# A decoder's token layers: the FFN's inner factors on VectorE, its rounding and the cross sums' normalisation on ScalarE, the batch loop unrolled

**Profiler page.** How to read it: one execution, slowest core, us unless ns; L and a number is a source line. 1 busy time by engine, 2 the same in 40 slices (tenths; PEclk the granted TensorE clock), 3 DMA queues, 4 the chain that set the end, 5 groups by cost and what they waited for, 6 DMA issues and landing times. The chain is left out here.

```text
span 1680.6 us, 22476 instructions
## 1 busy us (share of the span) xinstructions
PE 1340.9 (80%) x6745; PEld 599.7 (36%) x6758; DVE 1322.6 (79%) x2185; ACT 900.4 (54%) x1004; POOL 400.2 (24%) x377
## 2 busy tenths in 40 slices
PE   5773869999999989999999879887677777876632
PEld 3442422222222222222222146655555555554412
DVE  4566559899899989999999166679868986887566
ACT  2443356677677767777767711267325732672270
POOL 1111000000000000000010044345645564646246
PEclk9887779999999999999999989998989898979756
DMA  4579353221111111111210240220040000000000
GB/s 169 211 263 312 100 173 86 53 53 53 51 45 50 50 39 44 50 48 48 59 38 19 63 136 1 58 79 1 31 106 26 0 30 30 26 1 0 26 0 25
DMA packets 98495, 111.38 MB, mean 66 GB/s; under 512 B 33672, under 2 KB 77128, under 8 KB 97864
## 3 DMA queue, kind: packets, MB, share of 16 engines
q1 hardware_dynamic: 95816, 101.56, 20.4%
q0 software_dynamic: 2560, 8.39, 1.4%
HBM read 65.20 MB, written 36.04 MB: 60 GB/s over the span
## 5 line engine op out<-in xcount | busy, mean ns | idle before, releaser
L866 DVE TENSOR_REDUCE halves<-self_for_max 128x1 f32<-128x512 f32 x960 | 614.7, 685 | 27.9 <-PE self_for_max L782 21.2
L924 ACT ACTIVATE self_probs<-self_scores 128x1024 f32<-128x1024 f32 x512 | 496.1, 1021 | 204.0 <-PE self_scores L798 203.9
L818 PE MATMUL self_acc<-self_probs,self_v 128*32 128x512 f32 x2048 | 280.0, 612 | 2.4 <-issue 1.8
L1169 PE MATMUL tok_y_ps<-tok_vo,tok_pT 128*128 128x256 f32 (+1 forms) x640 | 161.3, 412 | 30.7 <-DVE tok_rp L1443 28.8
L1169 PEld LDWEIGHTS tok_y_ps<-tok_vo,tok_pT 128*128 128x128 f32 (+1 forms) x640 | 132.4, 210 | 62.9 <-DVE tok_rp L1443 26.2
L1125 PE MATMUL tok_s_ps<-tok_qk,tok_rT 128*128 128x462 f32 (+1 forms) x384 | 142.9, 523 | 5.4 <-DVE tok_e L1467 3.3
L851 POOL TENSOR_TENSOR x<-x,proj_b 128x2048 f32<-128x2048 f32 x1 | 4.5, 4514 | 595.3 <-DMA x<-in_x 595.3
L798 PE MATMUL self_scores<-self_q,self_k 112*128 112x512 bf16 x512 | 134.0, 382 | 1.6 <-DMA self_q<-self_max_rows_t 1.0
L1285 ACT COPY tok_pT<-tok_t_ps 128x512 f32<-128x512 f32 (+1 forms) x96 | 46.3, 514 | 147.8 <-PE tok_t_ps L1154 146.9
L1154 PE MATMUL tok_t_ps<-ident,tok_e 128*128 128x128 f32 x320 | 56.6, 320 | 84.5 <-POOL tok_e L1371 56.3
L782 PE MATMUL self_for_max<-self_k,self_q 48*128 48x512 bf16 x512 | 100.3, 388 | 13.0 <-DVE halves L866 13.0
(11 more groups left out here) (157 smaller groups left out, 1921.6 us busy)
## 6 DMA issues: line engine op xcount, KB each, us to landing
parts<-qkv_part SPq DMA_DIRECT2D x48, 256.0 KB, 4.2
qkv_swapped<-qkv_plain POOLq DMA_DIRECT2D x32, 256.0 KB, 3.2
self_q<-parts SPq DMA_DIRECT2D x96, 64.0 KB, 2.6
self_k<-parts SPq DMA_DIRECT2D x96, 64.0 KB, 2.4
cross_qk<-qkv_plain SPq DMA_DIRECT2D x8, 616.0 KB, 3.4
cross_rows<-qkv_swapped SPq DMA_DIRECT2D x8, 616.0 KB
tok_qk<-cross_qk SPq DMA_DIRECT2D x4, 1232.0 KB, 5.4
tok_vo<-cross_rows SPq DMA_DIRECT2D x4, 1152.0 KB, 8.4
```

Of the source, the lines that this page charges most:

```text
L818: mm = nc.tensor.matmul(acc[VW * h:VW * (h + 1)], value_columns(gl, tile, h), probs[:, step % 4, h], start=(tile == 0), stop=(tile == 7), ...
L866: nc.vector.tensor_reduce(halves[:, half, at, keys:keys + 1], for_max[:, (MAXIMA * gl + m) % 3], AX.X, ALU.max).then_inc(max_taken, 1)
L924: nc.scalar.activation(probs[:, step % 4, 2 * pair:2 * pair + 2], scores[:, pair], ACT.Exp, scale=float(D) ** -0.5).then_inc(exp_done, 1)
L1169: mm = nc.tensor.matmul(y_ps[:], pT[rows, k % 2, j], vo[rows, j], start=(j == 0), stop=(j == JT - 1))
```

**Starting point.**

| what | us |
|---|---|
| median of three runs (1686.98 to 1689.0) | 1687.66 |
| the profiled execution, its time / its span | 1682.38 / 1680.6 |
| busy in the span: TensorE / VectorE / ScalarE / GpSimd | 1340.9 / 1322.6 / 900.4 / 400.2 |
| from 1300 to 1350 us (steps 2 to 4 of batch 2), of 50: TensorE / VectorE / ScalarE / GpSimd | 37.31 / 45.37 / 35.33 / 28.43 |
| from 1350 to 1400 us (steps 5 and 6), of 50: the same | 33.88 / 39.00 / 12.23 / 30.65 |
| start of GpSimd's softmax product, steps 3, 4, 5, 6, 7 of batch 2 | 1324.67, 1343.71, 1360.44, 1380.74, 1400.55 |
| GpSimd, one quarter times the factors (mean of 16) | 4.67 |
| VectorE, one quarter rounded (mean of 16) | 2.154 |

**Computes.**

```python
x = _layernorm(x + self_attention(x, 16 heads of 16, rotary))
x = _layernorm(x + cross_attention(x, ctx_768))     # 16 heads, 77 context rows
x = _layernorm(x + ffn(x))

def _layernorm(x, axis=-1, eps=1e-05):
    m = jnp.mean(x, axis=axis, keepdims=True)
    v = jnp.var(x, axis=axis, keepdims=True)
    return (x - m) / jnp.sqrt(v + eps)

def act_quant(x):
    scale = 127.0 / jnp.clip(jnp.max(jnp.abs(x), axis=-1, keepdims=True), 1e-05)
    return jnp.clip(jnp.round(x * scale), -128, 127) / scale

def _L0_ffn_ref(x, w1, conv_w, conv_b, w2):          # 256 -> 1024 -> 256
    h = bit_linear(x, w1)                            # act_quant(x) times ternary weights
    h = depthwise_conv1d(h.transpose(0, 2, 1), conv_w, conv_b)   # 3 taps over the tokens
    h = jax.nn.silu(h.transpose(0, 2, 1))
    return bit_linear(h, w2)
```

**Modification.** GpSimd no longer multiplies the hidden quarters by the factors; VectorE does (`scale_hidden`), and ScalarE rounds them with two instructions in place of VectorE's one (`round_hidden`). The cross sums are normalised on ScalarE as x times rstd plus a shift that GpSimd computes; ScalarE also takes MAGIC off the quantised tokens, from a buffer that is now double. Two tiny VectorE instructions of the token scales are folded away. The output normalisations of a batch move to step 0 of the next body, a batch's first softmax sum moves into the output loop of the body before, and the loop over bodies 1 and 2 is written out.

```diff
--- before.py
+++ after.py
@@ -995,11 +995,14 @@
         pT = sb("pT", [P, 2, JT, P])
         cmax = sb("cmax", [P, 2, H])
         csum = sb("csum", [P, 2, H])
-        xq = sb("xq", [P, C])
+        xq = sb("xq", [P, 2, C])
         xi = sb("xi", [P, KT, C], BF16)
         x_amax = sb("x_amax", [P, KT])
         x_scale = sb("x_scale", [P, KT])
         x_dq = sb("x_dq", [P, KT])
+        x_shift = sb("x_shift", [P, KT])
+        minus_magic = sb("minus_magic", [P, 1])
+        plus_magic = sb("plus_magic", [P, 1])
 
         rf = sb("rf", [P, KT, C])
         xiT = sb("xiT", [P, CC, L], BF16)
@@ -1024,10 +1027,10 @@
 
         names = """sums_in inverted inverse_stored pool_consts dve_consts heads_in attn_out x_in xb_done y1_done
             qk_in vo_in rT_done rT_taken rb_done s_done cmax_done s_taken e_done csum_done inv_done pn_done
-            pt_done pT_taken proj_done pv_done y2_done amax_done clip_done recip_done scale_done dq_done
+            pt_done pT_taken proj_done pv_done y2_done amax_done scale_done dq_done x_shifted
             xq_magic xi_done xiT_done xiT_taken xrow_done rows_in rf_done
             h_done hs_done c1_done side_done c2_done c3_done g_done size_done gmax_done gT_done g_amax_done g_clip g_recip
-            g_scaled grow_done grows_in u_done gi_done out_done y3_done seen stored""".split()
+            g_scaled grow_done grows_in u_done u_magic gi_done out_done y3_done seen stored""".split()
         names += [f"{stream}_{what}" for stream in ("p", "x", "f") for what in ("stats", "aggr", "var", "rstd", "norm")]
         s = {name: sem(name) for name in names}
         stats = {stream: sb(f"{stream}_stats", [P, 2, 6]) for stream in ("p", "x", "f")}
@@ -1046,7 +1049,7 @@
 
             body(-1, True, False, False)
             body(0, True, True, False)
-            with engine.Fori(1, NB - 1) as b:
+            for b in range(1, NB - 1):
                 body(b, True, True, True)
             body(NB - 1, False, True, True)
             body(NB, False, False, True)
@@ -1306,6 +1309,22 @@
                 wait(act, "gmax_done", FT * b + m)
                 nc.scalar.activation(size[:], g[:, m], ACT.Abs).then_inc(s["size_done"], 1)
 
+            def normalise_cross(b, k):
+                wait(act, "x_shifted", KT * b + k + 1)
+                nc.scalar.activation(rx[:, k], rx[:, k], ACT.Identity, bias=x_shift[:, k:k + 1],
+                                     scale=rstd["x"][:, k:k + 1]).then_inc(s["x_norm"], 1)
+
+            def take_quantised(b, k):
+                wait(act, "xq_magic", KT * b + k + 1)
+                nc.scalar.activation(xi[:, k], xq[:, k % 2], ACT.Identity, bias=minus_magic[:]).then_inc(s["xi_done"], 1)
+
+            def round_hidden(b, chunk):
+                n, part = 4 * b + chunk + 1, quarter(chunk)
+                wait(act, "u_done", n)
+                nc.scalar.activation(g[part], g[part], ACT.Identity, bias=plus_magic[:]).then_inc(s["u_magic"], 1)
+                wait(act, "u_magic", n)
+                nc.scalar.activation(gi[part], g[part], ACT.Identity, bias=minus_magic[:]).then_inc(s["gi_done"], 1)
+
             def take_rows(done, count, taken):
                 wait(act, done, count)
                 nc.scalar.copy(rows[:].rearrange("p (a n) -> p a n", a=2), f_ps[:]).then_inc(s[taken], 1)
@@ -1320,17 +1339,29 @@
                         take_turned(b, k)
                         if k + 1 < KT:
                             exponential(b, k + 1)
+                        if k >= 1:
+                            normalise_cross(b, k - 1)
+                        if k >= 2:
+                            take_quantised(b, k - 2)
+                    if ffn and k in (5, 6):
+                        round_hidden(b - 1, k - 5)
+                    if ffn and k in (6, 7):
+                        round_hidden(b - 1, k - 4)
                     if ffn and 0 < k <= 4:
                         silu(b - 1, 2 * k - 1)
                     if ffn and k < 4:
                         two_taps(b - 1, 2 * k + 1)
                         silu(b - 1, 2 * k)
+                if cross:
+                    normalise_cross(b, KT - 1)
+                    take_quantised(b, KT - 2)
                 if project:
                     for k in range(KT):
                         wait(act, "rT_done", KT * (b + 1) + k + 1)
                         nc.scalar.copy(rT[:, :, k * P:(k + 1) * P],
                                        s_ps[:, k % 3, 0:C].rearrange("p (c n) -> p c n", c=CC)).then_inc(s["rT_taken"], 1)
                 if cross:
+                    take_quantised(b, KT - 1)
 
                     wait(act, "xiT_done", b + 1)
                     nc.scalar.copy(xiT[:], t_ps[:].bitcast(BF16)).then_inc(s["xiT_taken"], 1)
@@ -1347,11 +1378,14 @@
 
             act.sem_inc(s["g_done"], STARTS["g_done"])
             wait(act, "dve_consts", 2)
+            wait(act, "pool_consts", 1)
             every_batch(act, body)
 
         @block.gpsimd
         def _(pool):
             nc.gpsimd.memset(minus_half[:], -0.5)
+            nc.gpsimd.memset(minus_magic[:], -MAGIC)
+            nc.gpsimd.memset(plus_magic[:], MAGIC)
             nc.gpsimd.memset(eps[:], EPS).then_inc(s["pool_consts"], 1)
             wait(pool, "pool_consts", 1)
 
@@ -1364,6 +1398,10 @@
                 wait(pool, f"{stream}_var", n)
                 nc.gpsimd.tensor_tensor(rstd[stream][:, k:k + 1], rstd[stream][:, k:k + 1], minus_half[:],
                                         ALU.pow).then_inc(s[f"{stream}_rstd"], 1)
+                if stream == "x":
+                    wait(pool, "x_rstd", n)
+                    nc.gpsimd.tensor_scalar(x_shift[:, k:k + 1], mv["x"][:, k, 0:1], rstd["x"][:, k:k + 1], -1.0,
+                                            ALU.mult, ALU.mult).then_inc(s["x_shifted"], 1)
 
             def probabilities(b, k):
                 wait(pool, "inv_done", KT * b + k + 1)
@@ -1397,14 +1435,6 @@
                         left_tap(b - 1, 2 * k)
                     if project:
                         deviation("p", b + 1, k)
-                    if ffn and k in (5, 6):
-                        if k == 5:
-                            wait(pool, "grows_in", b)
-                        for chunk in range(2 * (k - 5), 2 * (k - 4)):
-                            part = quarter(chunk)
-                            nc.gpsimd.tensor_tensor(g[part], g[part],
-                                                    rows[:, part[2]].unsqueeze(1).to_broadcast([P, FT // 2, HALF]),
-                                                    ALU.mult).then_inc(s["u_done"], 1)
                 if cross:
                     deviation("x", b, KT - 1)
                 if ffn:
@@ -1483,21 +1513,14 @@
                 nc.vector.tensor_reduce(x_amax[:, at], rx[:, k], AX.X, ALU.max,
                                         apply_absolute_value=True).then_inc(s["amax_done"], 1)
                 wait(dve, "amax_done", n)
-                nc.vector.tensor_scalar(x_amax[:, at], x_amax[:, at], 1e-5, None, ALU.max).then_inc(s["clip_done"], 1)
-                wait(dve, "clip_done", n)
-                nc.vector.reciprocal(x_scale[:, at], x_amax[:, at]).then_inc(s["recip_done"], 1)
-                nc.vector.tensor_scalar(x_dq[:, at], x_amax[:, at], 1.0 / 127.0, None, ALU.mult).then_inc(s["dq_done"], 1)
-                wait(dve, "recip_done", n)
-                nc.vector.tensor_scalar(x_scale[:, at], x_scale[:, at], 127.0, None, ALU.mult).then_inc(s["scale_done"], 1)
+                nc.vector.tensor_scalar(x_dq[:, at], x_amax[:, at], 1e-5, 1.0 / 127.0, ALU.max, ALU.mult).then_inc(s["dq_done"], 1)
+                wait(dve, "dq_done", n)
+                nc.vector.reciprocal(x_scale[:, at], x_dq[:, at]).then_inc(s["scale_done"], 1)
                 wait(dve, "scale_done", n)
-                nc.vector.tensor_scalar(xq[:], rx[:, k], x_scale[:, at], MAGIC, ALU.mult,
+
+                wait(dve, "xi_done", n - 2)
+                nc.vector.tensor_scalar(xq[:, k % 2], rx[:, k], x_scale[:, at], MAGIC, ALU.mult,
                                         ALU.add).then_inc(s["xq_magic"], 1)
-                wait(dve, "xq_magic", n)
-                nc.vector.tensor_scalar(xi[:, k], xq[:], MAGIC, None, ALU.subtract).then_inc(s["xi_done"], 1)
-
-            def finish_cross(b, k):
-                normalise("x", b, k, rx[:, k])
-                quantise_tokens(b, k)
 
             def scaled_hidden(b, m):
                 if m == 0:
@@ -1545,15 +1568,21 @@
                 wait(dve, "g_recip", b + 1)
                 nc.vector.tensor_scalar(g_scale[:], g_scale[:], 127.0, None, ALU.mult).then_inc(s["g_scaled"], 1)
 
-            def round_hidden(b, chunk):
-                n, part = 4 * b + chunk + 1, quarter(chunk)
-                wait(dve, "u_done", n)
-                nc.vector.tensor_scalar(gi[part], g[part], MAGIC, MAGIC, ALU.add, ALU.subtract).then_inc(s["gi_done"], 1)
+            def scale_hidden(b, chunk):
```

(37 more changed lines are left out.)

**After the run.** Change in run time: -0.68%.

The changed kernel took 1675.48 us (median of 7 runs, 1667.17 to 1681.24) against 1689.0 us (1683.17 to 1694.87) for the kernel before in its runs on the same chips: ratio 0.9932, 95% interval 0.9903 to 0.996. That is 0.7% or about 11.5 us faster, where 40 us were forecast. The profiled execution took 1667.17 us and its span was 1665.4 us, against 1680.6 us before: 15.2 us less. 2.5 of these lie ahead of the token layers, in code that the change does not touch; the first softmax product of the token layers starts anywhere from 994.5 to 1011.2 us in the eight profiled kernels. From that product to the end the kernel before took 683.7 us and the changed one 671.0.

A forecast was written before the change was run, and what follows sets the result against it. Token steps 1 to 4 were taken as bound by a VectorE-ScalarE cycle, 5 and 6 by GpSimd's factor multiplications. Gains 12 + 25 + 4 + 5 + 6 - 9 = 43 us, 40 kept: 1648 us predicted, range 1630 to 1670.

The forecast's parts named there:

- the batch ends: Step 7 to step 1 of the next body: 5 us and 6 us gained, 9 us lost, so 2 us gained.
- the worked-out 43 us: Token layers: sum of all forecast gains and losses, 12 + 25 + 4 + 5 + 6 - 9, of which 40 was kept.
- hidden steps 1 to 4: Middle batches, 19 us steps: VectorE sheds about 2.2 us, ScalarE pays; net 1.4 us in some nine steps, 12 us gained.
- steps 5 and 6: Steps bound by GpSimd's 8.93 us of factor multiplications: 10 us gained in batches 1 and 2 each, about 5 in batch 3.
- the end of the program: GpSimd's 4.5 us and 17.52 us of rounding become 2.2 + 4 x 3.9 = 18 us: 4 us gained.
- 15 us for each such step: Steps behind GpSimd's 8.93 us of factor multiplications fall from 20 to about 15 us.
- ScalarE pays two instructions of about 376 ns: Token steps 1 to 4: ScalarE's cost inside the cycle, set against about 2.2 us taken from VectorE per token tile.
- ScalarE now normalises the last cross tile ahead of the rT copies: Batch ends: copies wait for statistics, GpSimd and one activation, about 3 us in three batches, 9 us lost.
- its way to be slower: Steps and batch ends: ScalarE's rounding delays PSUM copies, some 4 us each, giving about 1695 us; chance of slower 0.05.
- the written-out loop: Back edge of the loop over bodies 1 and 2: unrolling loses the 5.05 us gap, 5 us gained.
- the earlier softmax sum: Batch starts: first softmax sum, moved ahead of output normalisations, lets two batches start about 3 us earlier, 6 us gained.

**Why the prediction was wrong.**

The direction was right and the size was not: 40 us were forecast with a range of 18 to 58, and 11.5 us were measured (15.2 us in the profiled executions, whose stretches are used here, 12.7 of them in the token layers). The token layers are counted in steps, from the start of one of GpSimd's softmax products to the next; the middle ones are steps 1 to 6 of bodies 1 to 3, and the batch ends run from step 7 of a body to step 1 of the next. Against the worked-out 43 us, 15 were lost in the hidden steps 1 to 4 and 13 at the batch ends; in steps 5 and 6 the gain was 2.4 us smaller than forecast, at the end of the program it was 0.4 us smaller, and 2.5 us came from ahead of the token layers, where nothing was changed.

**What removed the time.** The main cause of the measured gain is that GpSimd no longer multiplies the hidden quarters by the factors ahead of the next softmax product, 8.93 us for the two of a step. Steps 5 and 6 of the three batches fell from 111.6 to 89.0 us, 22.6 us, where 25 were forecast. That step of the prediction holds. No run put the factors back alone; the other parts are ruled out one by one. With the normalisation and the subtraction given back to VectorE steps 5 and 6 took 92.4 us, with the softmax sum and the output normalisations in their old places 90.8 us, and body 3, which the loop never held, gained 5.6 of the 22.6 us.

The forecast said 15 us for each such step; they took 13.5 and 16.66 us in batch 1 and 13.5 and 19.55 us in batch 2. The longer one is TensorE's: VectorE now does a 2.28 us multiplication ahead of the projection sum that TensorE waits for, TensorE waits 2.6 us, and the 20 value matmuls behind this wait hold up the scores of step 6. They took 4.56 us in batch 1, at a granted clock of 1.00, and 7.45 us in batch 2, at 0.61. In the six kernels with the factors on VectorE, in batches 1 and 2 of each, step 6 took 12.1 us and the time of these matmuls, 16.65 to 19.68 us in all. Why one and the same wait was followed by the low clock in one batch and not in the other stays open.

**The hidden steps: 12 us forecast, 2.7 us lost.** The step that failed is "the change takes from VectorE, per token tile, a normalisation of 999 ns, a subtraction of 691 ns and two tiny instructions, about 2.2 us", with "ScalarE pays two instructions of about 376 ns" against it. The durations were in good part not VectorE's work: beside an idle GpSimd the same normalisation takes 0.41 us and the same subtraction 0.29 us. Nor could an earlier start be used. The scaling behind the normalisation takes 0.35 us when GpSimd is idle; under GpSimd's softmax product it ended about 0.15 us behind the product, whether it started 1.25, 0.62 or 0.11 us behind the product's start. With the normalisation cut to one column in the kernel before, the steps stayed at 19.0 us and the scaling grew from 1.19 to 1.78 us. What could be gained was the little that came after the product, 0.8 us up to the next instruction of the FFN. The two instructions that ScalarE got in exchange cost 0.9 to 1.0 us of the same cycle, in place of 0.75: with them on one column the step fell from 19.06 to 18.64 us, by exactly what they had shrunk. So the step stood at 19.04 before and 19.06 after, and giving the work back to VectorE left it at 18.96 us. The prediction also took all of steps 1 to 4 for steps of 19 us; only 2 and 3 are, and 2.4 of the 2.7 us were lost in 1 and 4. With the work back on VectorE the four steps took 214.1 us, against 217.4 in the changed kernel and 214.7 before.

The Trainium skill says in "SBUF — State Buffer", under "Who interferes with whom", that `tensor_scalar` on VectorE can enter a mode that uses the pair of ports shared with GpSimd, and that whoever starts first then blocks the other for its whole instruction. By that rule an earlier start buys nothing, and the trace agrees: 0.35 us alone, 2.29 us when started 0.11 us behind the start of a product of 2.24 us.

**The batch ends: 2 us gained forecast, 10.9 us lost.** The prediction set 9 us for "ScalarE now normalises the last cross tile ahead of the rT copies", 3 us each; these copies bring the turned projection sums out of PSUM, and TensorE waits for them. The wait itself measured 3.36 us at each of three ends, 10.1 us, as forecast. What the step left out is that TensorE's next work is slower after it (the 12 score matmuls took 6.03, 5.77 and 4.78 us in place of 4.4, together 3.4 us), and that the rounding of the last quarter, 4 us, also stands ahead of those copies. With the normalisation alone moved behind the copies the first end was repaired (29.88 to 24.27 us from step 7 to step 0) and the others hardly; with the rounding moved as well the waits were gone and the three ends took 145.1 us in place of 156.1. The ratio to the kernel before was 0.9874 in place of 0.9932. The prediction had this as its way to be slower, "ScalarE, in order and holding up to 8 us of rounding ahead of the copies out of PSUM that TensorE waits for"; it happened at the batch ends, at a smaller price.

The larger part of the miss at the ends lies on the other side of the sum. Against the wait the prediction set 11 us of gains, 5 from the written-out loop and 6 from the earlier softmax sum. But the kernel before took 145.2 us there, and with the two instructions moved and the waits gone it was still 145.1: the 11 us did not come.

In the Trainium skill, "TensorE: Matmul & The Clock Gate", under "What's actually happening", the array's clock is passed at half or full rate by how busy TensorE has lately been. The stretches agree: granted clock 1.00 before the 3.36 us wait, 0.50 just after it, and 1.00 in the score matmuls of the kernel without the wait.

**The earlier sum and the moved output normalisations: 6 us gained forecast.** Putting both back in their old places changed the two ends by +1.2 and -0.75 us, so they are worth about nothing. The step that failed is that a batch which starts earlier is done earlier. Batch 3 did start its first product 3.5 us sooner (38.75 against 42.26 us after step 7, 1.8 of them from faster scores), but its step 0 took 16.01 us against 11.75: the eight output normalisations now stand there ahead of a softmax sum, and beside GpSimd's work they take 4.76 us, against 2.64 us at the end of the old body. In batch 2 the start came 0.5 us sooner. The softmax sum inside the output loop starts early, but TensorE waits 1.66 us for the output bank behind it.

**The back edge of the loop: 5 us forecast, about 1.7 measured.** The prediction took the whole 5.05 us gap on GpSimd in the chain. In the kernel before, the end across the back edge was 1.67 us longer from step 7 to step 0 than the end without one (39.50 and 37.83 us); with the loop written out and the sum and the output normalisations in their old places the two were equal (42.27 and 42.26 us). Across the back edge VectorE's softmax sum started 1.50 us late, and GpSimd's gap lay beside VectorE's work, for which GpSimd had to wait in any case.

**The end: 4 us forecast, 3.6 measured.** Four multiplications of GpSimd and a rounding behind the last, 22.0 us of the chain, were replaced by one multiplication of VectorE and four roundings of ScalarE at 2 x 2.0 us, 18.2 us, as worked out.

**What to carry to other kernels.**

Before counting a VectorE instruction's duration as a gain, compare it with the same instruction where GpSimd is idle: if it is longer and ends when a GpSimd instruction ends, the time is GpSimd's and taking VectorE's work away returns little of it. An engine that is busy three quarters of a step can still be on its cycle; cut the step at four or five events and see which parts change. When work moves to an in-order engine, look at what stands behind it in that engine's list, at the ends of the stages too, and price TensorE's wait with the slower matmuls that may follow it. A gap in the chain of waits is an upper bound: see what the other engines do beside it before you count it as a gain.

**What the runs showed of the hardware.**

- A VectorE `tensor_scalar` of 128x256 in float32 took 0.35 us beside an idle GpSimd, and 1.19, 1.78 and 2.29 us when it started 1.25, 0.62 and 0.11 us behind the start of a 2.24 to 2.29 us GpSimd product. Each time it ended about 0.15 us behind the product.
- A wait of TensorE of 2.4 to 3.4 us was followed by score matmuls of 4.78 to 6.95 us in place of 4.4, and by value matmuls of 4.56 to 7.57 us, which take 4.56 at full clock. A wait of 1.6 us ahead of the value matmuls was followed by 4.56 us both times. The price of one and the same wait of 3.4 us varied by 1.25 us between the ends of one execution (6.03 and 4.78 us), and by 1.8 us between two kernels at the same place (6.55 and 4.78).
- An activation of 128x1 on ScalarE took 0.28 to 0.37 us, one of 128x256 0.49 to 0.60 us: in the chain, a cut from 256 columns to one saved 0.42 us for the pair.
